# Attention inside an audio tower kernel: softmax denominators by an all-ones product, with Ln, Exp and a Newton step

## What was changed

The denominators are now made by a product with a 92x128 tile of ones, which gives them on all 128 partitions at once. Their reciprocals are taken as exp(-ln(den)) on ScalarE (`guess`) and refined on VectorE: `rden = (den*guess - 2)*guess`, which is minus the reciprocal, so the output is subtracted from h. The columns, VectorE's reciprocal, the spreading transposes and ScalarE's copy are gone. The denominators of a group are made ahead of the value products of the group before it. The key/value tile moves from second to third place (K = 2) among the four tiles of a front window, its products are spread between the groups, and the order of the work on TensorE, ScalarE and VectorE is new. A table set of ScalarE is loaded at the start of the attention.

```diff
...
         hn = sb("hn", [P, 2, 2, KC, WT], F32R)
         scratch = sb("scratch", [P, 2 * WPART])
         squares = scratch[:, 0:QW]
-        rden = scratch[:, QW:QW + REP * GT]
+        guess = scratch[:, QW:QW + REP * GT]
+        rden = sb("rden", [P, REP * GT])
         o_norm = scratch[:, QW + REP * GT:QW + 2 * REP * GT]
         normed = sb("normed", [P, 2, QW])
         ssq = sb("ssq", [P, 4, REP])
...
         p_lo = sb("p_lo", [GT, 2, REP * GT], F32R)
         o_t = sb("o_t", [P, 2, REP, WT], F32R)
         other_seq = sb("other_seq", [GT, GSEQ])
-        ones = sb("ones", [GT, 2], F32R)
-        rden_col = sb("rden_col", [GT, REP])
+        ones = sb("ones", [GT, P], F32R)
         kv_ps = ctx.enter_context(nc.psum_tensor("kv_ps", [P, GPW, 2 * HD], F32))
         proj_ps = ctx.enter_context(nc.psum_tensor("proj_ps", [P, 2, DIM], F32))
         turn_ps = ctx.enter_context(nc.psum_tensor("turn_ps", [P, 2, DIM], F32))
...
         RAWS = len(first_raw)
 
         FIRST_PARTS = [(c, half) for half in range(2) for c in range(KC)]
-        K = 1
-        TILE_AT = [0, None, 1, 2]
+        K = 2
+        TILE_AT = [0, 1, None, 2]
 
         def count(at):
 
...
 
         @block.scalar
         def _(act):
+            act.preload_act_table_set("natural_log_exp_and_others")
             for n, (c, half) in enumerate(FIRST_PARTS):
                 cols = slice(half * WPART, half * WPART + WPART)
                 act.wait_ge(first_in[n % RAWS], 32 * (n // RAWS + 1))
...
                                    for a in (e[:, g % 2, :], turn_ps[0:GT, g % 2, 0:REP * GT])]
                         one = act.activation(*queries, ACT.Exp, bias=other_seq[:, j:j + 1], scale=float(HD) ** -0.5)
                     one.then_inc(exp_done, 1)
+
+                def probs_high(g):
                     if g >= 2 or not first_step(rear):
                         act.wait_ge(pv_done, 4 * r + g - 1)
                     act.wait_ge(exp_done, 4 * r + g + 1)
...
                     act.wait_ge(normalised, 4 * f + K + 1)
                     act.copy(v[:, 0], kv_ps[0:GT, :, HD:2 * HD]).then_inc(v_hi_done, 1)
 
-                def take_reciprocals(g):
-                    act.wait_ge(rden_spread, 4 * r + g + 1)
+                def guess_reciprocals(g):
+                    act.wait_ge(den_done, 4 * r + g + 1)
                     if g or not first_step(rear):
-                        act.wait_ge(o_norm_ready, 4 * r + g)
-                    act.copy(rden[:], den_ps[:, 0:REP * GT]).then_inc(rden_taken, 1)
+                        act.wait_ge(rden_ready, 4 * r + g)
+                    act.activation(guess[:], den_ps[:, 0:REP * GT], ACT.Ln).then_inc(ln_den_done, 1)
+                    act.wait_ge(ln_den_done, 4 * r + g + 1)
+                    act.activation(guess[:], guess[:], ACT.Exp, scale=-1.0).then_inc(guess_done, 1)
 
                 def out_high(g):
                     act.wait_ge(o_norm_ready, 4 * r + g + 1)
...
 
                 if rear:
                     exponent(0)
+                    probs_high(0)
                     exponent(1)
+                    probs_high(1)
                 if front:
                     square(0)
                 if rear:
+                    guess_reciprocals(0)
                     exponent(2)
-                    take_reciprocals(0)
+                    guess_reciprocals(1)
+                    probs_high(2)
                     out_high(0)
                     exponent(3)
-                    take_reciprocals(1)
+                if front:
+                    square(1)
+                if rear:
+                    guess_reciprocals(2)
+                    probs_high(3)
                     out_high(1)
                 if front:
+                    turned_high(0)
+                if rear:
+                    guess_reciprocals(3)
+                if front:
+                    turned_high(1)
+                if rear:
+                    out_high(2)
+                if front:
                     square(K)
-                if rear:
-                    take_reciprocals(2)
-                    out_high(2)
-                if front:
-                    square(2)
-                    turned_high(0)
-                if rear:
-                    take_reciprocals(3)
+                    square(3)
+                if rear:
                     out_high(3)
                 if front:
-                    square(3)
                     values_high()
-                    for s in range(1, 4):
-                        turned_high(s)
+                    turned_high(K)
+                    turned_high(3)
                     into, c, cols = next_part(front)
                     act.wait_ge(w_in, 32 * (f + 1))
                     if rear:
...
                     q_hi, q_lo = (q_t[:, k, :, g * GT:g * GT + GT] for k in range(2))
                     products(out, ((k_hi, q_hi), (k_lo, q_hi), (k_hi, q_lo)), True, True).then_inc(scores_done, 1)
 
+                def denominators(g):
+                    pe.wait_ge(p_lo_done, 4 * r + g + 1)
+                    if g or not first_step(rear):
+                        pe.wait_ge(residual_done, 4 * r + g)
+                    hi, lo = p_hi[:, g % 2, :], p_lo[:, g % 2, :]
+                    products(den_ps[:, 0:REP * GT], ((ones[:], hi), (ones[:], lo)), True, True).then_inc(den_done, 1)
+
                 def attended(g):
-                    pe.wait_ge(p_lo_done, 4 * r + g + 1)
                     if g == 0:
                         pe.wait_ge(v_lo_done, r + 1)
                     if g or not first_step(rear):
                         pe.wait_ge(o_norm_ready, 4 * r + g)
                     hi, lo = p_hi[:, g % 2, :], p_lo[:, g % 2, :]
-
-                    for n in range(REP):
-                        head = slice(n * GT, n * GT + GT)
-                        mm = products(den_ps[0:GT, REP * GT + 2 * n:REP * GT + 2 * n + 2],
-                                      ((hi[:, head], ones[:]), (lo[:, head], ones[:])), True, True)
-                    mm.then_inc(den_done, 1)
                     products(o_ps[:, 0:REP * GT], ((v[:, 0, g, :], hi), (v[:, 0, g, :], lo), (v[:, 1, g, :], hi)),
                              True, True).then_inc(pv_done, 1)
 
-                def spread(g):
-
-                    pe.wait_ge(rden_ready, 4 * r + g + 1)
-                    for n in range(REP):
-                        mm = pe.transpose(den_ps[:, n * GT:n * GT + GT],
-                                          rden_col[:, n:n + 1].broadcast_to([GT, P]), ident[0:GT, 0:GT])
-                    mm.then_inc(rden_spread, 1)
-
                 def output(j):
                     R = ROWS[j]
-                    if j == 0:
-                        pe.wait_ge(o_lo_done, 4 * r + 4)
+                    pe.wait_ge(o_lo_done, 4 * r + j + 2)
                     if j < 2 and front:
 
-                        pe.wait_ge(normalised, 4 * f + 3 + j)
+                        pe.wait_ge(normalised, 4 * f + TILE_AT.index(1 + j) + 1)
                     elif j < 2:
                         pe.wait_ge(h_added, TPW * r)
                     else:
...
                     query(0)
 
                 if rear:
+                    denominators(0)
+                    scores(2)
+                if front:
+                    keys_values(0)
+                    query(1, range(0, 2))
+                if rear:
+                    denominators(1)
                     attended(0)
-                    scores(2)
-                if front:
-                    keys_values(0, range(0, 1))
-                if rear:
-                    spread(0)
-                if front:
-                    keys_values(0, range(1, KC))
+                    scores(3)
+                if front:
                     keys_values(1)
-                if rear:
+                    query(1, range(2, KC))
+                if rear:
+                    denominators(2)
                     attended(1)
-                    scores(3)
-                if front:
-                    keys_values(2, range(0, 1))
-                if rear:
-                    spread(1)
-                if front:
-                    keys_values(2, range(1, KC))
+                if front:
+                    turn(0)
+                    keys_values(2)
+                    query(2, range(0, 2))
+                if rear:
+                    denominators(3)
+                    attended(2)
+                if front:
+                    turn(1)
                     keys_values(3)
-                if rear:
-                    attended(2)
-                if front:
-                    query(1, range(0, 2))
-                if rear:
-                    spread(2)
-                if front:
-                    query(1, range(2, KC))
+                    query(2, range(2, KC))
                 if rear:
                     attended(3)
-                if front:
-                    turn(0)
-                if rear:
-                    spread(3)
```

(146 more changed lines are left out.)

## The program it belongs to

```python
q = jnp.einsum('btc,chd->bthd', x_q, Wq)
k = jnp.einsum('btc,chd->bthd', x_q, Wk)
v = jnp.einsum('btc,chd->bthd', x_q, Wv)
q = _qk_norm(q)            # a * rsqrt(mean(a^2) + eps), per head
k = _qk_norm(k)
logits = jnp.einsum('bqhd,bkhd->bhqk', q, k) * scale
attn = jax.nn.softmax(logits, axis=-1)
out = jnp.einsum('bhqk,bkhd->bqhd', attn, v)
out = out.reshape(B, Tq, -1)
return out @ Wo            # added to h
```

## Where the time went without the edit

| what | value |
|---|---|
| time of the profiled execution | 2108.55 us |
| its span in the profile | 2106.9 us |
| TensorE (PE) busy | 1975.6 us, 94% |
| VectorE (DVE), ScalarE (ACT) busy | 1215.7 us, 965.2 us |
| steps with both halves of the attention | 31, 32.7 us each, about 265 to 1275 us of the span |
| stretch 700 to 764 us: PE, DVE, ACT busy | 62.66, 34.63, 28.68 us, granted clock 1.00 |
| DVE on 128x368: divide, out-low; on 92x368: p_lo | 534, 542 and 536 ns |
| DVE on 128x512: normalise, low part of the turned tile | 692 and 685 ns, issued 0.61 us apart |
| ACT on 128x368: copy of the spread reciprocals, out-high | 461 and 499 ns |

### One profiled run, no edit

How to read it: one execution, slowest core, us unless ns; L and a number is a source line. 1 busy time by engine, 2 the same in 40 slices (tenths; PEclk the granted TensorE clock), 3 DMA queues, 4 the chain that set the end, 5 groups by cost and what they waited for, 6 DMA issues and landing times. The chain is left out here.

```text
span 2106.9 us, 37975 instructions
## 1 busy us (share of the span) xinstructions
PE 1975.6 (94%) x12289; PEld 1711.9 (81%) x12289; DVE 1215.7 (58%) x2549; ACT 965.2 (46%) x2078; POOL 573.5 (27%) x910
## 2 busy tenths in 40 slices
PE   5998599999999999999999996699969999999997
PEld 3776488888888888888888885688858888999996
DVE  4998355555555555555555553444426666666663
ACT  2544244444444444445444442432115666666663
POOL 2555111111111111011110111210453555555443
PEclk9999699999999999999999997799989999999999
DMA  4343512021121111111112110765467888888883
GB/s 116 124 144 103 166 47 71 35 70 37 67 70 35 70 43 62 70 35 70 49 55 70 35 41 22 211 192 168 101 142 227 229 227 228 219 222 222 225 224 75
DMA packets 145519, 243.19 MB, mean 115 GB/s; under 512 B 43073, under 2 KB 96513, under 8 KB 140353
## 3 DMA queue, kind: packets, MB, share of 16 engines
q1 hardware_dynamic: 125840, 197.86, 30.9%
q0 software_dynamic: 19632, 44.75, 9.7%
HBM read 189.49 MB, written 53.06 MB: 115 GB/s over the span
## 5 line engine op out<-in xcount | busy, mean ns | idle before, releaser
L610 POOL TENSOR_TENSOR rs<-var,aminus_half 128x4 f32<-128x4 f32 (+2 forms) x128 | 128.9, 1007 | 918.6 <-DVE var L916 918.6
L731 PE MATMUL proj_ps<-aw_hi,hn 128*128 (+2 forms) x768 | 248.7, 405 | 20.7 <-DVE aw_lo L899 17.3
L731 PE MATMUL proj_ps<-aw_hi,o_t 128*128 (+3 forms) x768 | 250.7, 408 | 2.3 <-DVE o_t L951 2.3
L1880 PE MATMUL egu_ps<-ext_hi,ew_hi 128*128 128x256 f32 x840 | 241.9, 288 | 3.1 <-DVE ext_lo L1943 3.1
L1880 PE MATMUL egu_ps<-ext_hi,ew_lo 128*128 128x256 f32 x840 | 238.2, 284 | 0.0
L1880 PE MATMUL egu_ps<-ext_lo,ew_hi 128*128 128x256 f32 x840 | 236.5, 282 | 0.0
L731 PE MATMUL kv_ps<-aw_hi,hn 128*92 (+1 forms) x1024 | 191.3, 285 | 4.2 <-DVE aw_lo L899 4.2
L731 PEld LDWEIGHTS proj_ps<-aw_hi,hn 128*128 128x128 f32 (+1 forms) x768 | 136.4, 186 | 48.0 <-issue 22.0
L1880 PEld LDWEIGHTS egu_ps<-ext_hi,ew_hi 128*128 128x128 f32 x840 | 158.3, 188 | 14.2 <-issue 10.7
L1928 DVE TENSOR_TENSOR ew_lo<-eraw,ew_hi 128x896 fp32r<-128x896 f32 x120 | 130.7, 1089 | 66.6 <-ACT ew_hi L1822 66.6
L633 ACT ACTIVATE e<-turn_ps,other_seq 92x92 f32<-92x92 f32 x512 | 128.4, 329 | 85.8 <-PE turn_ps L731 85.8
(11 more groups left out here) (219 smaller groups left out, 4911.5 us busy)
## 6 DMA issues: line engine op xcount, KB each, us to landing
hn<-normed_t SPq DMA_DIRECT2D x32, 1472.0 KB, 6.9
eraw<-in_L_ffn_w SPq DMA_DIRECT2D x120, 224.0 KB, 2.9
eraw<-in_L_ffn_w SPq DMA_DIRECT2D x120, 192.0 KB, 3.9
eraw<-in_L_ffn_w SPq DMA_DIRECT2D x90, 256.0 KB, 4.5
sxt<-normed_t SPq DMA_DIRECT2D x8, 1472.0 KB, 7.6
normed_t<-ht POOLq DMA_DIRECT2D x16, 512.0 KB, 4.0
normed_t<-fht SPq DMA_DIRECT2D x16, 512.0 KB, 3.8
xin<-in_x SPq DMA_DIRECT2D x16, 460.0 KB
```

The source lines that it names most:

```text
L610: pool.tensor_tensor(rs[0:R, s, :], var[0:R, s, :], minus_half[0:R, :], ALU.pow)\
L731: mm = pe.matmul(out, lhs, rhs, start=start and n == 0, stop=stop and n == len(pairs) - 1)
L1880: mm = pe.matmul(gu_ps[:, m, k, :], lhs, rhs[:, i, c, :], start=c == 0 and q == 0, stop=c == KC - 1 and q == 2)
```

## A guess before measuring

TensorE's issue times plus waits were taken to set the step: 2.6 + 0.4 - 1.8 = 1.2 us less, 37 us over 31 steps, about 5 in the last, total 42 to 48; predicted 2063 us, range 2020 to 2092.

## Measured

The edit saved 2.7% of the run time.

The kernel after took 2052.14 us (median of 4, 2051.07 to 2052.81) against 2109.09 us before (median of 4): a ratio of 0.9727, 95% interval 0.9715 to 0.9739, 57 us less. Its profiled execution has a span of 2049.4 us.

The account below looks back on a forecast made before the run.

Parts of the forecast that it names:

- the wait before the last spread: On TensorE in each step: a short wait, counted within the about 4.0 us a step said to go.
- TensorE's work, as it was forecast: Attention loop: about 4.0 us a step removed, 1.4 to 1.6 added, so TensorE's own work falls about 2.6 us.
- slow starts: On TensorE: the slow first product behind each removed group of products, counted within the about 4.0 us a step.
- other small waits: TensorE's small waits in the loop, said to vanish: 0.4 us a step.
- The wait that the new order makes: Second output product waits for the third query tile's normalisation; VectorE's sums start later: about 1.8 us a step.
- The sum: Whole kernel: 1.2 us a step, 37 us over 31 steps, about 5 from the last; total 42 to 48 us.
- Both large terms: In each step: TensorE's own work falling by about 2.6 us, and its new wait of about 1.8 us.
- The added work on ScalarE and VectorE: Per group some 0.5 us on ScalarE and 0.9 on VectorE; room in sum, but not everywhere.
- The way to the other side: Ln, Exp, two VectorE passes (2.1 us) hold up next group's products; 1.5 us stall a step, near 2113 us; slower 0.08.

## Afterwards

### Why the prediction was right, and where it was off

- **Main cause.** TensorE's issue time set the step (62.66 us busy in 64), and the new arithmetic took 2.6 to 2.75 us of it from each of 31 steps: eight products of two columns (0.60 us) and four spreading transposes (0.27 us) a group gave way to two products of 368 columns (0.33 us), and the products behind them no longer start slowly. Putting the old denominators back into the new order cost 83 us (2135.03 against 2052.14 us), and 91 us (2090.0 against 1999.44 us) where the third query tile was served early and no wait hid any of it.
- **What the order gives.** With the old arithmetic and the third query tile served early, the new order took 2090.0 us, 18.3 us less than before: 0.47 us a step and 4.4 us in the last step, which has no front window beside it. About 0.4 us a step of that is the wait before the last spread, which goes with the new order.
- **TensorE's work, as it was forecast.** The forecast said that 4.0 us of products, slow starts and the wait before the last spread would go from a step, 1.4 us come and 0.4 us of other small waits vanish: 3.0 us less. The step without the new wait is 29.59 us against 32.81 us, 3.2 us less. Added up from the distances between the starts of all TensorE instructions of the 31 steps, 4.3 us of the named kinds went (two-column products 2.45, spreads 1.11, slow first value products 0.34, the wait before the last spread 0.41) and wide products of 1.35 us came; the rest gave 0.25 us. So the removed work was sized 0.3 us too small, and the other small waits some 0.15 us too large.
- **The wait that the new order makes.** It was forecast that the second output product would wait 1.8 us a step for the normalisation of the third query tile, because VectorE would first do four other operations (a low half of a turned tile, a divide, the key normalisation and an out-low). That wait appeared in all 31 steps, at 1.46 us between busy times and 1.65 us between starts. Serving that tile first on VectorE took 52.7 us off (2052.14 to 1999.44 us) and 1.60 us off each step. So of the 108 us that arithmetic and order bring without this wait (2107.6 to 1999.44 us) the wait took about half. The distance on TensorE stayed as forecast (3.6 us; 3.64 us before, 3.61 us with the wait gone). The mechanism was right and the term 0.2 us too large: the four operations held the sums back by 1.69 us (squares ready at 713.67 us, sums begun at 715.36 us), not 1.8.
- **The sum.** 3.2 - 1.6 = 1.6 us a step was measured, 1.2 forecast, so the 31 steps gave 50 us and not 37; the last step gave 7 us, 5 forecast, most of it (4.4 us) by the order. So 57 us came, 42 to 48 were forecast, 2063 us against 2052 us. Both large terms were a little off and both in the direction that made the gain larger.
- **The added work on ScalarE and VectorE.** It was forecast to have room in sum. Leaving the Newton step out gave only 4.5 us (2052.14 to 2047.66 us), 2.8 us of it in the last step and nothing in the 31 others, so its two passes of 0.54 us a group ran beside TensorE there. The Ln took 0.475 us and the Exp 0.513 us and they followed each other with 0.03 us between. The trace of the kernel after has a table load of 1.28 us at 214.13 us, ahead of the loop, and the next at 1281.49 us, behind it. The trace agrees here with the Trainium skill, "ScalarE: Activation LUTs", section "Table sets: the hidden batching unit": one set holds both functions, so that alternating between them needs no further load.
- **The way to the other side.** It was named, a chain of about 2.1 us from denominators to divide that holds up the next group, but priced at one stall of 1.5 us a step. In the kernel after no wait of that kind is left in the loop. Where the order did not hide it, it was worth much more: the new arithmetic in the old order took 2275.79 us, with 191 us of waits and a granted clock of 0.95 (257 to 1450 us), and moving Ln and Exp ahead of later exponentials alone brought that to 2150.2 us. So neither half of the change, as it stands, is a gain by itself: the arithmetic needs Ln and Exp early in ScalarE's queue, and even then took more than before in the old order, where the first output still waited for the last out-low (63.2 us in 31 steps). The new order with the old arithmetic was 1.3% slower than before (2135.03 us), and the wait for the third tile is more than all of that, since without it the kernel took 2090.0 us. How much of the hiding comes from issuing the denominators apart from the value products was not run by itself.

### What to carry to other kernels

Where TensorE is full, price products by the distance between their starts, not by their columns: many tiny products can cost more than one wide one that also spreads its result over all partitions, even if two other engines get more to do. Before a longer chain is put between two products, lay its first link on the next engine ahead of that engine's work for later groups, and issue the product that starts the chain early (the last was not tested by itself here). After reordering, go through the PSUM banks that are used again: if the reader had no slack and the distance on TensorE is unchanged, work put in front of the reader on its own engine becomes a wait of about the same length in each step (1.69 us of work, 1.60 us a step), and here moving that reader two or three places up in VectorE's queue was worth 53 us, where the whole new arithmetic was worth 83 to 91 us.

### What the runs showed of the hardware

- A product of two columns with a fresh 92x92 weight tile starts 0.08 us after the last (eight in 0.60 us), one of 368 columns with a 92x128 tile 0.17 us: half the cost for 1/184 of the columns.
- The loss from gaps can be more than the gaps: with four TensorE gaps a step of up to 2.5 us (191 us in 31 steps), in the new arithmetic in the old order, the granted clock of 257 to 1450 us was 0.95. After one gap of 2.53 us it was 0.50 (1.2 GHz) from 724.00 to 727.40 us, and products took 0.51 us instead of 0.33 us; so slow were 11 of the 124 second denominator products in the loop. Single gaps of 1.46 us a step, in the kernel after, left it at 1.00.
